# A fused FFT-attention and MLP kernel: where and by whom the MLP weights are folded and split

**Profiler page.** One profiled execution on the slowest core, in us unless ns is written; L12 is line 12 of the kernel. 1 busy time (PEld: TensorE's weight loads), 2 busy tenths in 40 slices (PEclk: granted clock), 3 DMA queues, 4 the chain that ended last, 5 costly groups with the idle time before them and its releaser, 6 DMA issues.

```text
span 1051.1 us, 13700 instructions
## 1 busy us (share of the span) xinstructions
PE 957.1 (91%) x4320; PEld 784.8 (75%) x4320; DVE 697.3 (66%) x989; ACT 392.1 (37%) x650; POOL 448.9 (43%) x387
## 2 busy tenths in 40 slices
PE   4899499999981799999999999799999999999995
PEld 4888388888861688888888887588777777877873
DVE  6889877888989511211332248996767788688685
ACT  3621322323211122422353253344434554545545
POOL 4588100002888886070054008741882333343432
PEclk9999799999996799999999999999999999999998
DMA  6214202121242521111022032123010301202002
GB/s 243 81 61 150 76 34 100 60 100 60 80 156 87 177 92 48 41 41 41 1 80 80 0 105 95 60 71 130 27 54 7 115 1 42 79 0 80 1 1 80
DMA packets 26153, 74.56 MB, mean 71 GB/s; under 512 B 2816, under 2 KB 2944, under 8 KB 24960
## 3 DMA queue, kind: packets, MB, share of 16 engines
q1 hardware_dynamic: 21504, 57.26, 15.2%
q0 software_dynamic: 4608, 16.78, 4.8%
HBM read 53.06 MB, written 20.97 MB: 70 GB/s over the span
## 4 chain that ended last, share of the span: by engine, by line
PE 67%; DVE 19%; issue 6%; POOL 4%; ACT 2%; DMA 2%; ACTq 0%; DVEq 0%; SPq 0%; POOLq 0%
PE ps L1399 18%; PE ps L1401 18%; PE ps L1400 18%; PE ps L1555 7%; PE ps L1556 7%; POOL wrk L527 1%; DVE praw L1220 1%; DVE praw L1222 1%; DMA spill_u<-wrk 1%; DVE act_h L1058 1%; DVE praw L1282 1%; DVE hid L1255 1%; DVE xs L1056 1%; DVE praw L1217 1%; DVE wrk L1152 1%
## 5 line engine op out<-in xcount | busy, mean ns | idle before, releaser
L1399 PE MATMUL ps<-rhs,arena 128*128 128x512 f32 x576 | 228.6, 397 | 43.0 <-ACT wrk L767 23.4
L1400 PE MATMUL ps<-rhs,arena 128*128 128x512 f32 x576 | 227.0, 394 | 0.0
L1401 PE MATMUL ps<-rhs,arena 128*128 128x512 f32 x576 | 226.8, 394 | 0.0
L1282 DVE SCALAR_TENSOR_TENSOR praw<-ps,gus,praw 128x512 f32<-128x512 f32 x264 | 183.2, 744 | 60.9 <-PE ps L1556 57.1
L1255 DVE TENSOR_TENSOR hid<-act_h,hid 128x512 fp32r<-128x512 f32 x64 | 51.2, 800 | 216.2 <-ACT hid L822 216.1
L1399 PEld LDWEIGHTS ps<-rhs,arena 128*128 128x128 f32 x576 | 109.9, 191 | 69.2 <-issue 23.8
L1555 PE MATMUL ps<-rhs,arena 128*128 128x512 f32 x352 | 139.2, 395 | 3.0 <-DVE rhs L1249 2.5
L1556 PE MATMUL ps<-rhs,arena 128*128 128x512 f32 x352 | 137.2, 390 | 0.0
L1401 PEld LDWEIGHTS ps<-rhs,arena 128*128 128x128 f32 x576 | 109.8, 191 | 23.6
L1400 PEld LDWEIGHTS ps<-rhs,arena 128*128 128x128 f32 x576 | 109.9, 191 | 22.3
L552 POOL TENSOR_TENSOR arena<-praw 128x256 f32 (+1 forms) x64 | 56.2, 879 | 162.5 <-PE ps L1401 151.5
(11 more groups left out here) (168 smaller groups left out, 1685.3 us busy)
## 6 DMA issues: line engine op xcount, KB each, us to landing
praw<-w_d POOLq DMA_DIRECT2D x32, 512.0 KB, 3.6
ev<-wT_d SPq DMA_DIRECT2D x4, 1024.0 KB, 6.8
stage<-xT_d SPq DMA_DIRECT2D x4, 1024.0 KB, 4.9
spill_t<-wrk SPq DMA_DIRECT2D x8, 512.0 KB, 3.1
spill_g<-ev SPq DMA_DIRECT2D x8, 512.0 KB, 3.7
spill_u<-wrk SPq DMA_DIRECT2D x8, 512.0 KB, 2.6
stage<-spill_t SPq DMA_DIRECT2D x4, 1024.0 KB, 5.5
stage<-spill_u SPq DMA_DIRECT2D x8, 512.0 KB, 3.7
```

Source lines behind the costliest of these rows:

```text
L1282: stt(acc(j, i), ps[:, bank[first][name, j, g]], gus[:, 2 * j + i, g:g + 1], acc(j, i), ALU.mult, ALU.add).then_inc(dve_c, VC.step(f"{name ...
L1399: nc.tensor.matmul(o, w_h, x_h, start=first, stop=False)
L1400: nc.tensor.matmul(o, w_h, x_l, start=False, stop=False)
L1401: return nc.tensor.matmul(o, w_l, x_h, start=False, stop=last)
```

**Old kernel.**

| what | us |
|---|---|
| median of the runs before | 1050.48 (1049.56 to 1050.51) |
| span of the profiled execution | 1051.1 |
| TensorE busy, whole span | 957.1 (91%) |
| VectorE busy | 697.3 (66%) |
| ScalarE busy | 392.1 (37%) |
| GpSimd busy | 448.9 (43%) |

**Computes.**

```python
x_hat = fft(x)
q, k, v = x @ Wq, fft(x @ Wk), fft(x @ Wv)
x_hat = x_hat + cumsum(conj(fft(q)) * k * v, axis=-2)
source_inv, source_f, target = conj(fft(x @ Ws)), fft(x @ Ws), fft(x @ Wt)
t_args = source_inv * x_hat
tr = concatenate([t_args.real, t_args.imag], axis=-1)      # 2048 x 1024
h = relu(tr @ W1 + b1) @ W2 + b2                           # W1 1024 x 2048, W2 2048 x 1024
x_hat = x_hat + target * complex(h[..., :d], h[..., d:]) - source_f * t_args
x = layernorm(x + real(ifft(x_hat)))
x = layernorm(x + ffn_fp4(x))                              # gate/up/down, silu, rms
```

**Modification.** Folding and splitting leave GpSimd's tensor operations. A block's mirror half is loaded into one of four new buffers `fold_w`; ScalarE negates its imaginary part; a second DMA adds the block's own half with `accum_op=ALU.add`; ScalarE writes the rounded hi part and VectorE subtracts for the lo part. GpSimd only issues the transfers. Eight blocks are done in each of the four projection tiles, at fixed places in the programs of ScalarE and VectorE. The first eight results go by DMA to the free arena slots; 24 go to a scratch tensor in HBM and are loaded into the arena slot by slot in the last tile, each when its slot's last product is done. `fold_w` and `praw` overlap other buffers' space in another order, and the MLP waits for the DMA of each block.

```diff
+NFOLD = 4
+EARLY = N_BW - NM
+PER_TILE = N_BW // NT
+NEG_AFTER = {2: 0, 5: 1, 7: 2, 10: 3, 12: 4, 15: 5, 17: 6, 20: 7}
+HI_AFTER = {5: 0, 8: 1, 10: 2, 13: 3, 15: 4, 18: 5, 20: 6, 22: 7}
+LO_AFTER = {("c2i", 0): 0, ("xh_i", 0): 1, ("s_ir", 0): 2, ("ux_i", 0): 3,
+            ("c1i", 1): 4, ("c2i", 1): 5, ("carry_i", 1): 6, ("t_i", 1): 7}
...
-                pool.wait_ge(ld_p[b], i * 16 + 16)
-                together(hi).then_inc(fold, 1)
...
-                nc.gpsimd.tensor_tensor(praw[:, b, 0], praw[:, b, 0], hi.bitcast(F32), ALU.subtract).then_inc(prep_rest, 1)
...
-                together(lo).then_inc(prep_b, 1)
...
+            def load_mirror(n):
+                b = n % NFOLD
+                if n >= NFOLD:
+                    pool.wait_ge(st_fold[b], 16 * (n // NFOLD))
+                pool.dma_start(folded(b)[:, 1], w12[n, :, 512:1024]).then_inc(ld_mirror[b], 16)
+
+            def accumulate_own(n):
+                b = n % NFOLD
+                pool.wait_ge(fold_neg, n + 1)
+                pool.dma_start(folded(b)[:, 1], w12[n, :, 0:512], accum_op=ALU.add).then_inc(add_own[b], 16)
+
+            def put(n):
+                b = n % NFOLD
+                pool.wait_ge(fold_lo, n + 1)
+                to = arena[:, b_slot(n)] if n < EARLY else folded_d[n - EARLY]
+                pool.dma_start(to, folded(b).bitcast(F32R)).then_inc(st_fold[b], 16)
+
+            def take(i):
+                n = EARLY + i
+                pool.wait_ge(pe_a, PA.at(NT - 1, f"m{i}"))
+                pool.wait_ge(st_fold[n % NFOLD], 16 * (n // NFOLD + 1))
+                if i >= EARLY:
+                    pool.wait_ge(ld_b[i % EARLY], 16 * (i // EARLY))
+                pool.dma_start(arena[:, b_slot(n)], folded_d[i]).then_inc(ld_b[i % EARLY], 16)
...
+            for n in range(N_BW):
+                accumulate_own(n)
+                if n:
+                    put(n - 1)
+                    if n + NFOLD - 1 < N_BW:
+                        load_mirror(n + NFOLD - 1)
+                k = n - (N_BW - PER_TILE)
+                if k >= 0:
+                    for i in range(3 * k, 3 * k + 3):
+                        if i < NM - 1:
+                            take(i)
+            put(N_BW - 1)
+            take(NM - 1)
...
+            def fold_steps(t, n):
+                if n in NEG_AFTER:
+                    i = NEG_AFTER[n]
+                    b = i % NFOLD
+                    imag = quad(folded(b)[:, 1])[:, :, 1]
+                    act.wait_ge(ld_mirror[b], t * (16 * PER_TILE // NFOLD) + 16 * (i // NFOLD + 1))
+                    nc.scalar.activation(imag, imag, ACT.Copy, scale=-1.0).then_inc(fold_neg, 1)
+                if n in HI_AFTER:
+                    i = HI_AFTER[n]
+                    b = i % NFOLD
+                    act.wait_ge(add_own[b], t * (16 * PER_TILE // NFOLD) + 16 * (i // NFOLD + 1))
+                    nc.scalar.activation(folded(b)[:, 0].bitcast(F32R), folded(b)[:, 1], ACT.Copy).then_inc(fold_hi, 1)
...
                     for n in range(12 * p, 12 * p + 11):
                         evacuate(t, n)
+                        fold_steps(t, n)
...
+                def fold_rest(name):
+                    i = LO_AFTER[name, p]
+                    f = folded(i % NFOLD)
+                    dve.wait_ge(fold_hi, t * PER_TILE + (i + 1))
+                    tt(f[:, 1].bitcast(F32R), f[:, 1], f[:, 0], ALU.subtract).then_inc(fold_lo, 1)
...
-                    pe.wait_ge(prep_b, n + 1)
+                    pe.wait_ge(*b_ready(n))
```

More of the change, by code:

```diff
@@ L234, in build @@
         rhs = sb("rhs", [P, 2, KT, TT], F32R)
+        with nc.sbuf_tensor("fold_w", [P, NFOLD, 2, 512], F32) as fold_w:
+            pass
+        praw = sb("praw", [P, 2, 2, 512])
         hid = sb("hid", [P, 2, 2, TT], F32R)
         stage = sb("stage", [P, KT, TT])
-        praw = sb("praw", [P, 2, 2, 512])
         wrk = sb("wrk", [P, 6, TT])
@@ L265, in build @@
         spill_g = nc.dram_tensor("spill_g", (NT, 2, P, 2, TT), F32, kind="Internal").ap()
+        folded_d = nc.dram_tensor("folded_d", (NM, P, 2, 512), F32R, kind="Internal").ap()
         x1_d = nc.dram_tensor("x1_d", (NT, KT, P, D), F32, kind="Internal").ap()
@@ L272, in build @@
         ld_stage, ld_u, ld_g, ld_res = sem("ld_stage"), sem("ld_u"), sem("ld_g"), sem("ld_res")
-        ld_p = [sem(f"ld_p{i}") for i in range(2)]
+        ld_mirror = [sem(f"ld_mirror{i}") for i in range(NFOLD)]
+        add_own = [sem(f"add_own{i}") for i in range(NFOLD)]
+        st_fold = [sem(f"st_fold{i}") for i in range(NFOLD)]
+        ld_b = [sem(f"ld_b{i}") for i in range(EARLY)]
         ld_gu = [sem(f"ld_gu{i}") for i in range(2)]
@@ L294, in build @@
         fin_std, fin_rstd, fin_shift, fin_norm = sem("fin_std"), sem("fin_rstd"), sem("fin_shift"), sem("fin_norm")
-        fold, prep_rest, prep_b = sem("fold"), sem("prep_rest"), sem("prep_b")
-        folds_seen = sem("folds_seen")
+        fold_neg, fold_hi, fold_lo = sem("fold_neg"), sem("fold_hi"), sem("fold_lo")
         dec_gu, prep_gu, dec_dn, split_s, prep_dn = (sem("dec_gu"), sem("prep_gu"), sem("dec_dn"), sem("split_s"),
@@ L349, in dn_raw, with folded, b_ready @@
             return praw[:, 1, i % 2, 0:D // 2], praw[:, 1, i % 2, D // 2:D]
+        def folded(b):
+            return fold_w[:, b]
+        def b_ready(n):
+            if n < EARLY:
+                return st_fold[n % NFOLD], 16 * (n // NFOLD + 1)
+            return ld_b[(n - EARLY) % EARLY], 16 * ((n - EARLY) // EARLY + 1)
         def wbuf(w):
@@ L466, in _ @@
                 sp.wait_ge(q, stored(1))
-            sp.wait_ge(prep_b, N_BW)
+            for q in st_fold:
+                sp.wait_ge(q, 16 * N_BW // NFOLD)
             for i in range(2):
@@ L534, in _ @@
                                         ).then_inc(w_lo[1], 1)
[L537 to L556, removed]
-                pool.wait_ge(ld_p[b], i * 16 + 16)
-                passed()
-                together(hi).then_inc(fold, 1)
-                pool.wait_ge(fold, n + 1)
-                passed()
-                nc.gpsimd.tensor_tensor(praw[:, b, 0], praw[:, b, 0], hi.bitcast(F32), ALU.subtract).then_inc(prep_rest, 1)
-                pool.wait_ge(prep_rest, n + 1)
-                passed()
-                together(lo).then_inc(prep_b, 1)
-                pool.wait_ge(prep_b, n + 1)
@@ L568, in slot_at @@
-            def slot_at(s):
-                v = arena[:, bass.ds(s, 1)]
-                return v[:, 0, 0], v[:, 0, 1]
+            def load_mirror(n):
[7 more added lines that the diff above has]
+                pool.dma_start(folded(b)[:, 1], w12[n, :, 0:512], accum_op=ALU.add).then_inc(add_own[b], 16)
@@ L574, in _ @@
             pool.wait_ge(i_lo, 1)
-            for b in range(2):
-                load_b(b, b)
+            for n in range(NFOLD):
+                load_mirror(n)
             pool.wait_ge(wf_mm, KT * len(WEIGHTS))
[L578 to L593, removed]
+            for n in range(N_BW):
[11 more added lines that the diff above has]
+            take(NM - 1)
             tt = nc.gpsimd.tensor_tensor
@@ L827, in mlp @@
                 after(t)
+            for b in range(2, NFOLD):
+                act.wait_ge(st_fold[b], 16 * N_BW // NFOLD)
             mlp(0, False, next_operand)
@@ L1093, in pair @@
                     nc.vector.tensor_copy(W[2][0:1], W[1][0:1]).then_inc(dve_a, did("c1fix"))
+                else:
+                    fold_rest("c1i")
                 vr, vi = got(V_, 0), got(V_, 1)
@@ L1107, in pair @@
                     nc.vector.tensor_copy(W[0][0:1], W[3][0:1]).then_inc(dve_a, did("c2fix"))
+                fold_rest("c2i")
                 after("c2i")
@@ L1118, in pair @@
                 nc.vector.tensor_copy(carry[:, 2 * p + 1:2 * p + 2], W[3][:, TT - 1:TT]).then_inc(dve_a, did("carry_i"))
+                if p == 1:
+                    fold_rest("carry_i")
                 xr, xi = got(X_, 0), got(X_, 1)
@@ L1123, in pair @@
                 if p == 0:
+                    fold_rest("xh_i")
                     dve.wait_ge(pe_a, PA.at(t, f"m{a_slot(X_, 0, 1)}"))
@@ L1133, in pair @@
                 tt(W[5], si, W[2], ALU.mult).then_inc(dve_a, did("s_ir"))
+                if p == 0:
+                    fold_rest("s_ir")
                 after("s_ii")
@@ L1137, in pair @@
                 tt(W[4], W[4], W[5], ALU.subtract).then_inc(dve_a, did("t_i"))
+                if p == 1:
+                    fold_rest("t_i")
                 if p == 0:
@@ L1162, in pair @@
                 tt(W[3], W[3], xi, ALU.add).then_inc(dve_a, did("ux_i"))
+                if p == 0:
+                    fold_rest("ux_i")
             dve.wait_ge(w_lo[1], len(WEIGHTS))
```

**Predicted.** The prediction took TensorE to set the projections' pace only while VectorE, slowed by GpSimd's folds, keeps up. From 1050.5 us it took 42.9 us of waits and added 10 us: 1017.6, rounded to 1018 us, range 1005 to 1036.

**Effect.** The kernel now needs 0.67% more time.

The changed kernel takes 1058.28 us in the median of four runs (1056.97 to 1059.28), the kernel before beside it 1050.23 us (1049.56 to 1050.51). The ratio is 1.0067 with a 95% interval of 1.0053 to 1.0081: the change makes the kernel slower by 8 us. The profiled execution's span is 1055.0 us, against 1051.1; the two profiled executions lie closer together than the medians, and the times go by the medians.

The account below looks back on a forecast made before the run.

Parts of the forecast that it names:

- What the folds on GpSimd cost: Projections: GpSimd's folding slows VectorE, so the next operand comes late; 42.9 us of TensorE waits, nearly all removable.
- The added work on VectorE and ScalarE: Each projection tile: eight VectorE subtractions, some 5.5 us; eight ScalarE negations and eight copies, below 10 us.
- The 10 us allowed: Projections: VectorE's chains give back some of the gain, taken as 2.5 us a tile, 10 us in all.
- ScalarE "mostly waits for TensorE and can carry that": Projection tiles: ScalarE has room for the added negations and copies, below 10 us a tile; no cost in the sum.
- the sum: Whole kernel: 1050.5 us less 42.9 us of waits plus 10 us given back, 1017.6 us, rounded to 1018.
- The reloads of the last tile "may hold ScalarE briefly": Last tile: three reloads per fold lie behind one another in one queue; no size given.
- The way to slower: Projections: accumulating loads land after ScalarE's three evictions, stopping TensorE; 2 us for 32 blocks, 64 us, 1072 us; slower 0.09.

**Why the prediction was wrong.**

**What the folds on GpSimd cost: right.** The prediction took GpSimd's folding for the reason that VectorE's steps were slow and the next operand late, and put the recoverable waits at 42.9 us. In the last tile of the kernel before, the cumulative sum on VectorE took up to 2.17 us and the four operand steps 5.17 us together; after the change the cumulative sum takes 1.28 us and the four steps 2.49 us. The rows of the operand steps, before and after:

```profile
341.09 5.17 DVE L1144 TENSOR_TENSOR rhs<-stage,rhs 128x512 fp32r<-128x512 f32 x4
...
351.85 2.49 DVE L1184 TENSOR_TENSOR rhs<-stage,rhs 128x512 fp32r<-128x512 f32 x4
```

When the order of issue on GpSimd is mended as told below, TensorE's waits in the projections are 9.4 us in place of 42.9, and the kernel takes 1010.25 us against 1052.33. The Trainium skill, SBUF — State Buffer, section "SBUF: two separate sides", states that a VectorE operation with two SBUF inputs and a GpSimd operation that reads SBUF exclude one another for a whole instruction; the times of one such step, 2.2 us beside GpSimd operations of 0.7 to 1.5 us and 0.69 us without, agree with that.

**The added work on VectorE and ScalarE: right in size.** The prediction put the eight subtractions of a tile at 682 ns each and the copies and negations at up to 0.6 us; they measured 687, 630 and 412 ns. The 10 us allowed for what they cost is close to the 9.4 us of waits that stay when the order of issue is mended. No run leaves the subtractions out, so it is not shown that these 9.4 us are theirs.

**ScalarE "mostly waits for TensorE and can carry that": this step failed.** It was argued from ScalarE's idle time, which says only how much work fits, not what a wait in its program does. The change put into ScalarE's order, between the evictions, 32 waits for accumulating loads, the DMA transfers that add a block's own half. In the changed kernel 25 of them held it, for 111.0 us in all, longest 12.2 us, and the sum had no term for this. Evictions and the hi parts stood behind them, VectorE waited 45.5 us for hi parts in the middle of its chain, and the next operand came late at every tile end: 7.7, 7.2, 7.2 and 30.7 us, 52.8 us in place of the 42.9 us of waits that had been removed.

**The main cause of the slower kernel is the order of issue on GpSimd, not the amount of work.** With two changes to that order alone, the same arithmetic, transfers and bytes take 1010.3 us, 0.960 of before, in place of 1058.3 us, 1.007 of before. The first change bears on every tile. GpSimd loaded the next mirror half right after storing a folded block from the same buffer, and waited 138 us in all for those stores to land; the following accumulating load stood behind that wait. With the mirror load moved one block later and nothing else changed, that wait fell to 1.0 us, TensorE's waits at the first three tile ends fell from 22.1 to 7.3 us in all and that of the last from 30.7 to 17.2 us, and the kernel took 1026.1 us, 0.976 of before.

**The reloads of the last tile "may hold ScalarE briefly": mis-sized.** These are the 24 folded blocks that go from HBM into the arena in the last tile. They were mentioned and given nothing in the sum. With all 24 reloads issued after the last store, and the rest as in the change, the kernel took 1033.4 us, 0.983 of before, and the last tile's wait fell from 30.7 to 3.4 us. The two causes overlap: the ratio falls by 0.031 with the mirror load moved, by 0.023 with the reloads moved and by 0.046 with both. The overlap is in the last tile, where 17.2 us of wait are left with the first, 3.4 us with the second and 2.2 us with both: the store that GpSimd waited for was itself slow among the reloads (up to 12.4 us).

**What a wait costs after it has ended: a term that was left out.** The sum counted TensorE's waits alone. Between the kernel before and the one with both orders mended, the span of the profiled execution fell by 43.0 us, from 1051.1 to 1008.1 us, and 8.2 us of that is TensorE's busy time for the same 4320 matmul instructions, which fell from 957.1 to 948.9 us. The windows of TensorE, first before, then in the mended kernel, show where it comes from:

```profile
core 0: us, PE busy (x), PEclk, DMA share, GB/s
...
126.00:132.00 6.00, 3.03 (x7) 0.50 0.40 154
...
113.00:117.00 4.00, 3.17 (x14) 1.00 0.68 262
```

At the first tile's end TensorE stood still for 12.2 us before the change, and the seven matmul instructions that followed in the window to 132 us ran at a granted clock of 0.50, the 1.2 GHz level; with the orders mended it stood still for 1.7 us there and the clock stayed at 1.00, the 2.4 GHz level. So a removed wait gave back more than its own length. By these figures that is most of why the mended kernel lies below the 1018 us of the sum, but no run sets the clock apart.

**The way to slower was named, but not what makes the loads late.** The prediction's contrary case was that accumulating loads land later than ScalarE's three evictions allow, at 64 us for the 32 blocks and 1072 us in all. That chain did happen, and TensorE's waits came to 54.0 us. But the loads' own length was not the reason: their median from issue to landing is 4.4 us, against 3.0 us for a plain load of the same 256 KB, and with both orders mended they take 5.2 us and hold ScalarE for only 15.6 us. They were late because they were issued late, and in the last tile also because the reloads were ahead of them. The step left out was to follow GpSimd's program line by line: what does it wait for between a negation and its accumulating load? The answer stands in the diff: a store of block n-1 and, right behind it, the load of the mirror half into that same buffer.

How long such a wait is could be bounded from the spills of the same 512 KB in the kernel before, with medians of 2.6 to 3.7 us. The Trainium skill, DMA: Bandwidth & Descriptors, section "Anatomy of one DMA — SWDGE (gpsimd) path", gives a fixed part of about 2 us and a part by bytes for a transfer issued from GpSimd. By that an estimate for 512 KB is 3.2 us; the shortest store here took 2.9 us, and the median was 4.9 us beside the other transfers. The measured median decides.

**What to carry to other kernels.**

When work moves from an engine to DMA, the engine that issues it becomes a chain of waits in program order: for each transfer, list what stands before it, above all a load into a buffer whose store was issued just now. With several buffers in a ring, wait for the store before last; one block's slack was worth 32 us here, with no buffer and no transfer added. And a wait put between an engine's evictions has to be judged by its length, not by the engine's busy share; transfers that nobody needs yet go behind those that an in-order engine waits for.

**What the runs showed that was not expected.**

GpSimd's transfers take much longer under load. With reloads between, an accumulating load of 256 KB took up to 12.6 us from issue to landing and a store of 512 KB up to 13.3 us, where medians are 4.4 and 4.9 us. Whether they waited in GpSimd's queue or for the DMA engines, which the other queues use too, no run separates. In the kernel with the mirror load moved alone, the DMA engines' share in the last tile is 0.99 at 316 GB/s:

```profile
core 0: us, PE busy (x) PEld busy (x) DVE busy (x) ACT busy (x) POOL busy (x), PEclk, DMA share, GB/s
...
250.00:310.00 60.00, 52.01 (x229) 42.60 (x227) 39.71 (x64) 17.85 (x35) 25.51 (x42) 0.96 0.99 316
```

The reloads issued in one go after the last store, 0.53 us apart where nothing held them, took 10.9 us each in the median and still came in time for the MLP: TensorE's one wait at its start is 2.4 us, for `hid`. Issuing an accumulating load also occupied GpSimd for 0.92 us, against 0.55 us for a plain one.
